# A vision-transformer tower with eight experts: half a step of the shared expert is put ahead of the top-two choice, logits of six tiles are made with the router weights stationary, and VectorE's steps in image 0 are reordered

## The chip, the core and the metric

The kernel runs on one core of a Trainium2 chip. The time is device microseconds (us) from launch to end of that core. TensorE (PE in the profile) multiplies matrices into PSUM; a PE row is one matmul, a PEld row the loading of its stationary operand. VectorE is DVE, ScalarE is ACT, GpSimd is POOL, and SyncE (SP) issues most transfers. Each engine takes its instructions in the order written in the program, and they wait for each other on semaphores (counters).

## The reference

Four images of 64 x 64 become 256 tokens of 192 features each, 1,024 tokens in all. They go through one attention block and one mixture of experts, with residuals:

```python
h = tok(x)                                  # three patch levels, fused by Wf
a = layernorm(h);  q, k, v = heads(a @ W_qkv.T)          # 12 heads of 64
h = h + concat(softmax(q @ k.T * 8) @ v) @ W_out.T
f = layernorm(h).reshape(1024, 192)
p, i = top_k(softmax(f @ Wr), 2);  p = p / p.sum(-1)     # 8 experts
# each expert takes its 320 best-scored tokens, by score
routed = scatter_add(weight * (silu(d @ w1) * (d @ w3)) @ w2)   # d: the expert's tokens
shared = (silu(f @ s1) * (f @ s3)) @ s2                  # all tokens
out = h + routed + shared
```

All is float32. Precise products are made from a rounded part ("hi") and a rest ("lo"): five matmuls for one product (`product`, L550 to L556).

## The kernel before, in words

The program is written out by hand, engine by engine; nothing is scheduled by a planner. The order of the lines in each engine's block is the order of its instructions.

**Tokens (to about 45 us).** Patches are gathered, turned and fused into `h`. Where TensorE would have nothing to do, `keep_busy` (L593) issues idle matmuls of 512 columns. `normalize` (L1534) makes the normalized rows `xn` of an image, `turn_x` (L713) transposes them, ScalarE rounds them (`xt_hi`), VectorE makes the rest (`xt_lo`). `split_wq` (L1401, L1406) makes the rests of the attention weights in pieces.

**Attention, image by image (to about 188 us).** The function `image` stands in each engine's block and runs over 12 heads. In head step `hd`, TensorE projects a pair of heads (`project_q`, `project_k`, products at L552 to L556), makes scores (L774), turns probabilities (L786) and multiplies them by the values (L802). ScalarE rounds the projections (L1198) and takes exponentials (L1214). VectorE makes the rests of q (`rest_q`, L1545) and k (`rest_k`, L1550), the maxima (`head_max`, L1554) and the normalization (`head_norm`, L1560 and L1562). All projections of an image share one PSUM bank, so `project_q` waits until the rest of the k before it has been read: `pe.wait_ge(k_ready, ...)`. In image 0, VectorE also works off a list of ten small steps, the inverse standard deviations (L1466 to L1475), a few per call of `tick`.

**Shared expert and choice of experts (188 to 252 us).** The shared expert has twelve steps n = 0 to 11 (512 tokens x 128 hidden features each). `shared_part(n, 0)` makes the gate and `shared_part(n, 1)` the up half of a step, five matmuls of 512 columns each; below they are called S n.0 and S n.1. ScalarE applies Silu to the gate half (L1296, `gate_ready`), VectorE multiplies the two (`shared_mul`, L1688, `hid_ready`); this multiplication is called mul n. A gate half needs a free PSUM bank, which stands as

```python
pe.wait_ge(hid_ready, n - 1)     # mul n-2 has been done
```

`logits` (L560 to L564) makes the router's logits tile by tile (128 tokens), with the tokens stationary and 8 columns moving. When the last tiles 6 and 7 are done, VectorE runs the top-two choice as a chain of small steps, with mul 1 and mul 2 between them (L1688 after the first and the second choice), until `topk_ready`. TensorE then turns the scores (L984), ScalarE copies them, and the ranking loop begins. It has 16 steps i = 2t + k (token tile t, choice k): TensorE puts rows of scores into PSUM (`score_rows(i)`, L991), VectorE counts who is ahead (L1785, L1786), and after both choices of a tile it computes the slots (`find_slots`) and does mul 5 + t. TensorE's queue in step i holds `score_rows(i)`, some counting matmuls (L1019), and one half of the shared expert. GpSimd scatters the tokens to their slots as they become known (L500).

After the loop come the down projections of the shared expert, one tile of 128 tokens each (`shared_tile`, L1006), whose sums VectorE adds to `h` (`add_shared`, L1758, `ys_read`). Between tiles 5 and 6, TensorE turns the first expert's tokens, which have come back from the slots (L1064).

**Experts (252 to 372 us).** Eight experts one after the other, each with twelve products and three down projections (L1093, L1097).

Of the kernel before, what the change touches and what calls it, by code (L numbers as in the profile page):

```python
# [66 lines left out]
def vit_tower(nc, ins, out):  # L67
    with ExitStack() as ctx:
# [159 lines left out]
        moments_1 = sem("moments_1")  # L228
        wq_hi_ready = sem("wq_hi_ready")
# [34 lines left out]
        logits_done = sem("logits_done")  # L264
        lsh_ready = sem("lsh_ready")
# [65 lines left out]
        OUT_BANK = (6, 4, 5, 7)  # L331
# [214 lines left out]
        def _(pe):  # L546
# [145 lines left out]
            keep_busy(1)  # L692
# [13 lines left out]
            keep_busy(2)  # L706


            def turn_x(b):
                pe.wait_ge(xn_ready, b + 1)  # L710
# [100 lines left out]
            turn_x(0)  # L811
            fuse(1, (1,))
            pe.wait_ge(wq_hi_ready, 2)
            def logits(tiles):
# [19 lines left out]
            def image(b, last, first=False):  # L834


                for hd in range(HEADS):
# [19 lines left out]
                    if hd == 3:  # L857

                        pe.wait_ge(v_ready, 4 * b + 1)
                        if first:  # L860
                            pe.wait_ge(wq_split, 4)
                        project_v(1, 0, 7)
# [18 lines left out]
                else:  # L881
# [41 lines left out]
            pe.wait_ge(wq_split, 3)  # L923
# [17 lines left out]
            def shared_part(n, half):  # L941
# [6 lines left out]
                elif half == 0:  # L948
                    pe.wait_ge(hid_ready, n - 1)
                    if n == NGAP:  # L950
                        pe.wait_ge(gate_ready, n)
                else:
# [12 lines left out]
            pe.wait_ge(x2_lo_ready, 3)  # L965
# [14 lines left out]

            pe.wait_ge(topk_ready, 1)
# [13 lines left out]
            shared_part(NGAP, 0)  # L995
# [27 lines left out]
            def shared_tile(t):  # L1023
# [4 lines left out]
                else:  # L1028
                    pe.wait_ge(ys_read, t - 3)
                shared_out(t, OUT_BANK[t % 4])  # L1030

            for i in range(2 * NT):
# [16 lines left out]
                part = i + 1  # L1049
# [56 lines left out]
            pe.wait_ge(ys_read, NT)  # L1106
# [14 lines left out]
        def _(sc):  # L1121
# [175 lines left out]

            silu(0, MSTEPS[0][1], SHARED_CHUNK)
# [53 lines left out]
        def _(vec):  # L1352
# [159 lines left out]
            run(moments_of(0))  # L1512
            vec.wait_ge(h_in, 2)
# [14 lines left out]
            def normalize(b):  # L1528
# [6 lines left out]
                x.then_inc(xn_ready, 1)  # L1535
# [30 lines left out]
            normalize(0)  # L1566
            vec.wait_ge(h_in, 4)
# [22 lines left out]
            split_wq(1, slice(2, 3))  # L1590
# [349 lines left out]
```

## Time and profile before

| what | us |
|---|---|
| three runs | 378.61, 379.15, 381.0 (median 379.15) |
| the profiled execution, its own time | 378.75 |
| its span, first to last instruction | 376.8 |
| TensorE busy in the span | 351.0 |
| VectorE busy in the span | 241.1 |
| ScalarE busy in the span | 172.7 |
| GpSimd busy in the span | 139.8 |

A busy engine does not bound the kernel in every stage. A wait is read from the row of the instruction that waited: the idle time before it and what released it stand in brackets at the row's end. Where two rows of one engine follow each other without a bracket, the difference of their starts is what the first one cost the engine.

### The profile page before, as it was taken

What the parts mean: (1) busy time and instruction counts of PE and PEld (TensorE: products, weight loads), DVE (VectorE), ACT (ScalarE), POOL (GpSimd) and SP (SyncE); (2) the same over time, 40 slices, a digit from 0 to 9 for tenths busy, and PEclk for the clock granted to TensorE, in tenths of its full rate; (3) what the DMA queues carried; (4) which work ended last, traced back from release to release, by engine and by line L of the source; (5) the groups of instructions that cost most, each with busy time, mean ns of one, the idle gap of its engine ahead of it and who ended that gap; (6) DMA issues with size and microseconds to landing.
All of it is one profiled execution on the core that took longest, in us unless ns stands there. A gap on an engine that the chain in (4) does not pass through costs nothing.

```text
span 376.8 us, 7404 instructions
## 1 busy us (share of the span) xinstructions
PE 351.0 (93%) x2575; PEld 300.2 (80%) x2575; DVE 241.1 (64%) x700; ACT 172.7 (46%) x463; POOL 139.8 (37%) x122
## 2 busy tenths in 40 slices
PE   0999998999999999999899999999999999999994
PEld 0667676778777877887577767999999999999984
DVE  1967799764985687567867699523456465474430
ACT  1164366885788588667634611013223332332321
POOL 7775013542561342000021055601553743735314
PEclk9999999999999999999999999999999999999999
DMA  7911900014363000000000012268518549354022
GB/s 204 306 12 14 387 2 3 0 24 143 145 201 155 0 0 0 3 1 2 0 2 1 0 57 84 84 169 350 128 32 263 186 109 291 130 160 90 7 21 26
DMA packets 14716, 35.72 MB, mean 95 GB/s; under 512 B 3488, under 2 KB 10256, under 8 KB 13408
## 3 DMA queue, kind: packets, MB, share of 16 engines
q1 hardware_dynamic: 8800, 24.93, 19.8%
q0 software_dynamic: 5888, 10.43, 11.1%
q8 instruction: 16, 0.26, 0.3%
q14 instruction: 12, 0.10, 0.1%
HBM read 27.63 MB, written 7.75 MB: 94 GB/s over the span
## 4 chain that ended last, share of the span: by engine, by line
PE 81%; DVE 11%; issue 3%; ACT 2%; DMA 2%; POOL 1%; SPq 0%; DVEq 0%; POOLq 0%; ACTq 0%
PE bank L552 8%; PE bank L1093 8%; PE bank L556 6%; PE bank L555 6%; PE bank L553 6%; PE bank L554 6%; PE bank L802 5%; PE bank L774 5%; PE bank L786 4%; PE bank L1006 4%; PE bank L904 4%; PE bank L1097 3%; PE bank L585 2%; DVE wins L1785 2%; DMA x<-in_x 2%
## 5 line engine op out<-in xcount | busy, mean ns | idle before, releaser
L1296 ACT ACTIVATE gate<-bank 128x320 f32<-128x320 f32 (+1 forms) x60 | 28.1, 469 | 68.2 <-PE bank L556 68.2
L1688 DVE TENSOR_TENSOR he<-gate,bank 128x320 f32<-128x320 f32 x48 | 23.4, 488 | 49.5 <-PE bank L556 49.5
L517 POOL DMA_INDIRECT out_tokens<-ye,wn x24 | 37.7, 1569 | 27.3 <-DVE ye L1825 9.5
L1214 ACT ACTIVATE prob<-bank,negmax 128x256 f32<-128x256 f32 x96 | 44.5, 473 | 4.4 <-DVE negmax L1554 4.4
L1554 DVE TENSOR_REDUCE negmax<-bank 128x2 f32<-128x512 f32 x48 | 32.8, 685 | 15.8 <-PE bank L774 15.5
L527 POOL TENSOR_SCALAR we<-raw 128x3072 fp32r<-128x3072 f32 x6 | 16.5, 2751 | 49.7 <-PE bank L556 43.5
L1093 PE MATMUL bank<-w2e,he 128*128 128x192 f32 x192 | 33.3, 330 | 0.0
L1562 DVE TENSOR_SCALAR prob<-prob,rinv 128x256 f32<-128x256 f32 x96 | 31.9, 374 | 1.7
L1093 PEld LDWEIGHTS bank<-w2e,he 128*128 128x128 f32 x192 | 31.0, 190 | 0.9
L552 PE MATMUL bank<-xd_hi,we 128*128 128x320 f32 x96 | 30.7, 320 | 0.4 <-DVE h L1758 0.4
L786 PE MATMUL bank<-ident,prob 128*128 128x128 f32 x192 | 29.1, 274 | 0.6 <-ACT prob_t L1223 0.6
L555 PE MATMUL bank<-xd_hi,we 128*128 128x320 f32 x96 | 29.6, 309 | 0.0
L553 PE MATMUL bank<-xd_lo,we 128*128 128x320 f32 x96 | 29.6, 309 | 0.0
L556 PE MATMUL bank<-xd_hi,we 128*128 128x320 f32 x96 | 29.6, 309 | 0.0
L554 PE MATMUL bank<-xd_lo,we 128*128 128x320 f32 x96 | 29.6, 309 | 0.0
L1223 ACT ACTIVATE prob_t<-bank 128x512 f32<-128x512 f32 x48 | 28.9, 602 | 0.6 <-PE bank L786 0.5
L417 POOL DMA_INDIRECT g<-in_x,idx_s x24 | 24.8, 1035 | 7.8 <-issue 7.0
L500 POOL DMA_INDIRECT slots_in<-xs,slot x16 | 15.9, 993 | 27.6 <-DVE slot L1777 23.7
L802 PE MATMUL bank<-prob_t,v 128*64 128x256 f32 x192 | 26.0, 392 | 0.1
L1331 ACT ACTIVATE ye<-bank,wn 128x192 f32<-128x192 f32 (+1 forms) x24 | 9.5, 394 | 32.9 <-PE bank L1093 26.6
L774 PE MATMUL bank<-ks,qs 64*128 64x256 f32 x288 | 23.4, 295 | 0.8 <-ACT prob L1214 0.6
L786 PEld LDWEIGHTS bank<-ident,prob 128*128 128x128 f32 x192 | 21.8, 140 | 2.7 <-issue 2.5
(274 smaller groups left out, 878.8 us busy)
## 6 DMA issues: line engine op xcount, KB each, us to landing
raw<-in_w SPq DMA_DIRECT2D x8, 1536.0 KB, 7.0
w2e<-in_w SPq DMA_DIRECT2D x6, 576.0 KB, 6.4
slots_in<-empty POOLq DMA_DIRECT2D x4, 645.0 KB, 4.1
xd<-slots_in SPq DMA_DIRECT2D x8, 258.0 KB, 6.6
raw<-in_w POOLq DMA_DIRECT2D x4, 384.0 KB, 3.5
w2e<-in_wqkv SPq DMA_DIRECT2D x1, 1152.0 KB
wq_rest<-in_wqkv SPq DMA_DIRECT2D x1, 1152.0 KB
w2e<-in_w POOLq DMA_DIRECT2D x2, 576.0 KB, 5.9
```

Of the source, the lines that this page charges most:

```text
L517: nc.gpsimd.indirect_dma_start(out=out, out_offset=bass.IndirectOffsetOnAxis(ap=wn[0:rows, par, s, 1:2].bitcast(I32), axis=0), in_=ye[0:ro ...
L552: mm(dst, w[:, 2], x_hi[:, 0], start=True, stop=False)
L553: mm(dst, w[:, 0], x_lo[:, 0], start=False, stop=False)
L554: mm(dst, w[:, 1], x_lo[:, 1], start=False, stop=False)
L555: mm(dst, w[:, 1], x_hi[:, 1], start=False, stop=False)
L556: return mm(dst, w[:, 0], x_hi[:, 0], start=False, stop=True)
L774: t = mm(bank[:, (2 * p + side) % 3, half * TOK:(half + 1) * TOK], qs[rows, at, q_part, cols], ks[rows, at, k_part], start=(i == 0), stop= ...
L786: t = nc.tensor.transpose(bank[:, 3, sh * TOK + half * P:sh * TOK + (half + 1) * P], prob[:, hd % 3, half, sh * P:(sh + 1) * P], ident[:])
L802: t = mm(bank[side * DH:(side + 1) * DH, 5, 0:TOK], v[:, sh, hd * DH:(hd + 1) * DH], prob_t[:, hd % 4, sh], start=(sh == 0), stop=(sh == 1))
L1093: t = mm(bank[:, bk, 0:D], he[:, m, s * P:(s + 1) * P], w2e[:, par, m], start=(m == 0), stop=(m == FM - 1))
L1214: last = fn(prob[:, at, half], bank[:, at, half * TOK:(half + 1) * TOK], ACT.Exp, bias=negmax[:, at, half:half + 1], accum_out=rowsum[:, a ...
L1554: nc.vector.tensor_reduce(negmax[:, hd % 3], bank[:, hd % 3, :].rearrange("p (h s) -> p h s", h=2), AX.X, ALU.max, negate=True).then_inc(m ...
```

## The change

1. **Prologue.** `keep_busy(1)` after the first fused half becomes `keep_busy(3)`, and the `keep_busy(2)` ahead of the first `turn_x` goes. VectorE signals each half of image 0's normalized rows (`xn_half_ready`), and TensorE turns the halves one by one. The last piece of `split_wq` is moved: its two instructions go from the start of image 0 to before the second token half and to after `normalize(0)`.
2. **Image 0 on VectorE.** `head_max(0, 3)` and `head_norm(0, 2)` are called ahead of head step 0, and the first `tick` calls are left out, so that the ten small steps come later.
3. **Logits.** The logits of tiles 0 to 5 are made in two products with the router weights stationary (512 and 256 tokens moving), after the last output projection of attention; ScalarE copies the 8 x 768 result, and six small transposes put it where the choice reads it. Tiles 6 and 7 stay as they were, but S 1.1 now stands ahead of them.
4. **Half a step ahead.** S 5.0 stands ahead of the wait for `topk_ready`, and in the ranking loop step i issues half number i + 2 in place of i + 1.
5. **Down projections.** Tiles 4 to 7 use the banks (4, 5, 6, 7) in place of (6, 4, 5, 7). The first expert's first product waits for six tiles to have been added (`ys_read`), its second for all eight.

```diff
+        OUT_BANK = (6, 4, 5, 7, 4, 5, 6, 7)          # was (6, 4, 5, 7)
...
             pe.wait_ge(units_picked, 4)
-            keep_busy(1)
+            keep_busy(3)
...
             fuse(1, (2, 3))
-            keep_busy(2)
...
-            turn_x(0)
+            for half in range(2):
+                pe.wait_ge(xn_half_ready, half + 1)
+                for c in range(KC):
+                    t = nc.tensor.transpose(bank[:, 6, c * TOK + half * P:c * TOK + (half + 1) * P], xn[:, half, c * P:(c + 1) * P], ident[:])
+            t.then_inc(xt_done, 1)
...
+            def logits_ahead():
+                for first, end in ((0, 512), (512, AHEAD_TOKENS)):
+                    x = product(bank[0:EXPERTS, 2 + first // 512, 0:end - first], wr, x2_hi[:, :, first:end], x2_lo[:, :, first:end])
+                x.then_inc(logits_ahead_done, 1)
+
+            def turn_logits():
+                pe.wait_ge(logits_ahead_copied, 1)
+                for t in range(AHEAD_TOKENS // P):
+                    nc.tensor.transpose(bank[:, 0, t * EXPERTS:(t + 1) * EXPERTS], ahead_logits[:, t * P:(t + 1) * P], ident[0:EXPERTS, 0:EXPERTS])
...
-                    pe.wait_ge(x2_lo_ready, 2)
-                    logits((0, 1))
                     pe.wait_ge(o_ready, PAIRS * B)
                     project_out_part(0, 4, (PAIRS - 1,)).then_inc(oproj_done, 1)
                     project_out_part(1, 7, (PAIRS - 1,)).then_inc(oproj_done, 1)
+                    pe.wait_ge(x2_lo_ready, 3)
+                    logits_ahead()
...
             shared_part(0, 0)
-            logits((2, 3))
             shared_part(0, 1)
-            logits((4, 5))
+            turn_logits()
+            shared_part(1, 0)
             pe.wait_ge(resid_done, NT)
             turn_x2(3)
-            shared_part(1, 0)
+            shared_part(1, 1)
             pe.wait_ge(x2_lo_ready, 4)
             logits((6, 7)).then_inc(logits_done, 1)
-            shared_part(1, 1)
             for n in range(2, NGAP):
                 shared_hidden(n)
+            shared_part(NGAP, 0)
             pe.wait_ge(topk_ready, 1)
...
-            shared_part(NGAP, 0)
+            shared_part(NGAP, 1)
...
-                part = i + 1
+                part = i + 2
...
                 for m in range(FM):
+                    if m == 1 and isinstance(e, int) and e == 0:
+                        pe.wait_ge(ys_read, NT)
...
-            pe.wait_ge(ys_read, NT)
+            pe.wait_ge(ys_read, NT - 2)
...
+            sc.wait_ge(logits_ahead_done, 1)
+            fn(ahead_logits, bank[0:EXPERTS, 2:4, :]..., ACT.Copy).then_inc(logits_ahead_copied, 1)
             silu(0, MSTEPS[0][1], SHARED_CHUNK)
...
+                if first:
+                    head_max(0, 3)
+                    head_norm(0, 2)
                 for hd in range(HEADS):
-                    if 0 < hd < HEADS - 2:
+                    if (1 if first else 0) < hd < HEADS - 2:
                         head_max(b, hd + 2)
...
-                    tick(2)
-                    if 0 < hd < HEADS - 1:
+                    tick(0 if first and hd < 2 else 2)
+                    if (1 if first else 0) < hd < HEADS - 1:
                         head_norm(b, hd + 1)
...
-                    tick(1)
+                    tick(0 if first and hd < 2 else 1)
...
-                    tick(3 if hd < 3 else last)
+                    tick(0 if first and hd == 0 else 3 if hd < 3 else last)
```

Three places show what the written order now gives. The words in brackets are the semaphores that an instruction waits for; line numbers after the change differ by some tens.

**VectorE in image 0, around the rest of the fourth k** (`ks`, the last row before; ninth row after; `qs` is the rest of the fourth q, `negmax` a maximum, `prob` a normalization, `ve`, `rstd`, `nt`, `hv` the small steps). Before:

```order
L1545 SCALAR_TENSOR_TENSOR qs<-bank,qs 128x256 [waits q_hi_ready]
L1469 TENSOR_TENSOR nt<-rstd 128x6 [waits dve_step]
L1470 SCALAR_TENSOR_TENSOR nt<-nt,ve 128x6 [waits dve_step]
L1471 SCALAR_TENSOR_TENSOR rstd<-nt,rstd 128x6 [waits dve_step]
L1554 TENSOR_REDUCE negmax<-bank 128x2 [waits scores_done_odd]
L1472 TENSOR_TENSOR nt<-rstd 128x6 [waits dve_step]
L1473 SCALAR_TENSOR_TENSOR nt<-nt,ve 128x6 [waits dve_step]
L1560 RECIPROCAL rinv<-rowsum 128x2 [waits exp_done]
L1562 TENSOR_SCALAR prob<-prob,rinv 128x256 [waits dve_step]
L1562 TENSOR_SCALAR prob<-prob,rinv 128x256
L1474 SCALAR_TENSOR_TENSOR hv<-nt 128x6 [waits dve_step]
L1550 TENSOR_TENSOR ks<-bank,ks 128x256 [waits k_hi_ready]
```

After:

```order
L1589 TENSOR_SCALAR prob<-prob,rinv 128x256
L1572 SCALAR_TENSOR_TENSOR qs<-bank,qs 128x256 [waits q_hi_ready]
L1577 TENSOR_TENSOR ks<-bank,ks 128x256 [waits k_hi_ready]
L1581 TENSOR_REDUCE negmax<-bank 128x2 [waits scores_done_odd]
L1587 RECIPROCAL rinv<-rowsum 128x2 [waits exp_done]
L1589 TENSOR_SCALAR prob<-prob,rinv 128x256 [waits dve_step]
L1589 TENSOR_SCALAR prob<-prob,rinv 128x256
L1572 SCALAR_TENSOR_TENSOR qs<-bank,qs 128x256 [waits q_hi_ready]
L1577 TENSOR_TENSOR ks<-bank,ks 128x256 [waits k_hi_ready]
L1489 TENSOR_SCALAR ve<-mv 128x6 [waits dve_step]
L1490 TENSOR_SCALAR rstd<-ve 128x6 [waits dve_step]
L1491 TENSOR_SCALAR rstd<-rstd 128x6 [waits dve_step]
```

The rest of k stood behind eight small steps, a maximum and a normalization since the rest of q; now it follows the rest of q at once, and the small steps come behind it.

**TensorE around the wait for the top-two choice** (`x_hi,ws` and `x_lo,ws` rows are the halves of the shared expert, five rows each; `score` and `oh` rows the turning of the scores). Before, from the last row of S 4.1:

```order
L556 MATMUL bank<-x_hi,ws 128x512
L984 MATMUL bank<-ident,score 40x128 [waits topk_ready]
L984 MATMUL bank<-ident,score 40x128 x7
L984 MATMUL bank<-ident,oh 40x128 x8
L552 MATMUL bank<-x_hi,ws 128x512 [waits gate_ready,hid_ready]
L553 MATMUL bank<-x_lo,ws 128x512
L554 MATMUL bank<-x_lo,ws 128x512
L555 MATMUL bank<-x_hi,ws 128x512
L556 MATMUL bank<-x_hi,ws 128x512
```

After, from the start of S 5.0:

```order
L559 MATMUL bank<-x_hi,ws 128x512 [waits gate_ready]
L560 MATMUL bank<-x_lo,ws 128x512
L561 MATMUL bank<-x_lo,ws 128x512
L562 MATMUL bank<-x_hi,ws 128x512
L563 MATMUL bank<-x_hi,ws 128x512
L1003 MATMUL bank<-ident,score 40x128 [waits topk_ready]
L1003 MATMUL bank<-ident,score 40x128 x7
L1003 MATMUL bank<-ident,oh 40x128 x8
L559 MATMUL bank<-x_hi,ws 128x512 [waits hid_ready,gate_ready]
```

Before, the turning followed S 4.1; now the five matmuls of S 5.0 stand between them, and S 5.1 follows where S 5.0 followed.

**TensorE in the ranking loop, steps 2 and 3** (`sc_t,oh_t` rows are `score_rows`, two for each step here; `noh,wins` rows are counting). Before, from `score_rows(2)` through S 6.1 and `score_rows(3)` to the first matmul of S 7.0:

```order
L991 MATMUL bank<-sc_t,oh_t 128x384 [waits rank_read]
L991 MATMUL bank<-sc_t,oh_t 128x512
L552 MATMUL bank<-x_hi,ws 128x512 [waits gate_ready]
L553 MATMUL bank<-x_lo,ws 128x512
L554 MATMUL bank<-x_lo,ws 128x512
L555 MATMUL bank<-x_hi,ws 128x512
L556 MATMUL bank<-x_hi,ws 128x512
L991 MATMUL bank<-sc_t,oh_t 128x384 [waits rank_read]
L991 MATMUL bank<-sc_t,oh_t 128x512
L1019 MATMUL bank<-noh,wins_0 128x8
L1019 MATMUL bank<-noh,wins_1 128x8
L552 MATMUL bank<-x_hi,ws 128x512 [waits hid_ready]
```

After, the same stretch:

```order
L1010 MATMUL bank<-sc_t,oh_t 128x384 [waits rank_read]
L1010 MATMUL bank<-sc_t,oh_t 128x512
L559 MATMUL bank<-x_hi,ws 128x512 [waits hid_ready]
L560 MATMUL bank<-x_lo,ws 128x512
L561 MATMUL bank<-x_lo,ws 128x512
L562 MATMUL bank<-x_hi,ws 128x512
L563 MATMUL bank<-x_hi,ws 128x512
L1010 MATMUL bank<-sc_t,oh_t 128x384 [waits rank_read]
L1010 MATMUL bank<-sc_t,oh_t 128x512
L1038 MATMUL bank<-noh,wins_0 128x8
L1038 MATMUL bank<-noh,wins_1 128x8
L559 MATMUL bank<-x_hi,ws 128x512 [waits gate_ready]
```

Between the two `score_rows` stood a half that waits for ScalarE (`gate_ready`); now a half stands there that waits for VectorE's multiplication (`hid_ready`), and the half that waits for ScalarE comes behind.

## Rows read from the trace of the kernel before

**Rows 1.** the page, part 1: busy us, share of the span, instructions

```profile
PE 351.0 (93%) x2575; PEld 300.2 (80%) x2575; DVE 241.1 (64%) x700; ACT 172.7 (46%) x463; POOL 139.8 (37%) x122
```

**Rows 2.** by stretch: length, busy us of PE, PEld, DVE, ACT, POOL; clock; DMA

```profile
45.00:66.00 21.00, 18.04 (x147) 15.18 (x148) 19.73 (x59) 13.35 (x45) 4.62 (x5) 1.00 0.07 28
...
208.00:240.00 32.00, 30.45 (x197) 24.12 (x195) 28.36 (x115) 8.91 (x12) 13.81 (x14) 1.00 0.15 54
...
376.00:377.00 1.00, 0.00 (x0) 0.00 (x0) 0.00 (x0) 0.00 (x0) 0.00 (x0) 0.50 0.00 0
```

**Rows 3.** timeline of PE, end of prologue: start us, duration, instruction

```profile
43.13 0.76 PE L593 MATMUL bank<-x_hi 128*128 128x512 f32 x2
43.73 0.60 PE L713 MATMUL bank<-ident,xn 128*128 128x128 f32 x4
```

**Rows 4.** timeline of DVE, start of image 0

```profile
54.93 0.55 DVE L1401 TENSOR_TENSOR wq<-w2e,wq 128x384 fp32r<-128x384 f32 x1
...
56.57 0.42 DVE L1545 SCALAR_TENSOR_TENSOR qs<-bank,qs 128x256 fp32r<-128x256 f32 x1
...
59.05 0.42 DVE L1550 TENSOR_TENSOR ks<-bank,ks 128x256 fp32r<-128x256 f32 x1
```

**Rows 5.** timeline of PE, image 0: fifth project_q and fifth project_k

```profile
59.52 0.39 PE L552 MATMUL bank<-xt_hi,wq 128*128 128x256 f32 x1 [1.88 <-DVE ks L1550]
...
61.76 0.39 PE L552 MATMUL bank<-xt_hi,wq 128*128 128x256 f32 x1
```

**Rows 6.** timeline of PE, logits to the turning of the scores

```profile
188.63 0.27 PE L560 MATMUL bank<-wr,x_hi 128*128 128x8 f32 x1
...
189.77 0.90 PE L904 MATMUL bank<-wo,ot 128*128 128x192 f32 x4
...
195.63 0.63 PE L918 MATMUL bank<-ident,xs 128*128 128x128 f32 x4
...
202.71 0.51 PE L552 MATMUL bank<-x_hi,ws 128*128 128x512 f32 x1 [0.19 <-DVE hs L1688]
...
207.46 1.03 PE L984 MATMUL bank<-ident,score 128*40 128x128 f32 x8
```

**Rows 7.** timeline of DVE, choice: mul 1, and the last step

```profile
201.97 0.69 DVE L1688 TENSOR_TENSOR hs<-gate,bank 128x512 f32<-128x512 f32 x1
...
207.09 0.22 DVE L1746 SCALAR_TENSOR_TENSOR score<-rt 128x64 f32<-128x64 f32 x1
```

**Rows 8.** timeline of DVE, ranking loop: mul 5, counts 2, 3, 10, 11

```profile
216.60 0.69 DVE L1688 TENSOR_TENSOR hs<-gate,bank 128x512 f32<-128x512 f32 x1
217.21 1.15 DVE L1785 TENSOR_SCALAR_CACHE_REDUCE wins<-bank,xs 128x896 bf16<-128x896 f32 x1
...
218.55 1.15 DVE L1785 TENSOR_SCALAR_CACHE_REDUCE wins<-bank,xs 128x896 bf16<-128x896 f32 x1
...
231.85 0.61 DVE L1785 TENSOR_SCALAR_CACHE_REDUCE wins<-bank,xs 128x384 bf16<-128x384 f32 x1
...
232.66 0.62 DVE L1785 TENSOR_SCALAR_CACHE_REDUCE wins<-bank,xs 128x384 bf16<-128x384 f32 x1
```

**Rows 9.** timeline of PE, ranking loop: score_rows 3, S 8.0, score_rows 6, 11

```profile
216.98 0.58 PE L991 MATMUL bank<-sc_t,oh_t 128*128 128x384 f32 x2
...
221.40 0.50 PE L552 MATMUL bank<-x_hi,ws 128*128 128x512 f32 x1 [0.49 <-DVE hs L1688]
...
222.67 0.56 PE L991 MATMUL bank<-sc_t,oh_t 128*128 128x128 f32 x2
...
231.64 0.34 PE L991 MATMUL bank<-sc_t,oh_t 128*128 128x384 f32 x1
```

**Rows 10.** DVE and PE: mul 11, tiles 1 to 5, the first expert

```profile
236.95 0.69 DVE L1688 TENSOR_TENSOR hs<-gate,bank 128x512 f32<-128x512 f32 x1
...
237.70 10.01 PE L1006 MATMUL bank<-w2s,hs 128*128 128x192 f32 x60
...
252.71 0.42 PE L552 MATMUL bank<-xd_hi,we 128*128 128x320 f32 x1 [0.45 <-DVE h L1758]
```

More of the change, by code:

```diff
@@ L228, in vit_tower @@
         moments_1 = sem("moments_1")
+        xn_half_ready = sem("xn_half_ready")
         wq_hi_ready = sem("wq_hi_ready")
@@ L264, in vit_tower @@
         logits_done = sem("logits_done")
+        logits_ahead_done = sem("logits_ahead_done")
+        logits_ahead_copied = sem("logits_ahead_copied")
         lsh_ready = sem("lsh_ready")
@@ L328, in vit_tower @@
         COUNT_BANK = (None, 7, 7, 7, 7, 0, 2, 0)
-        OUT_BANK = (6, 4, 5, 7)
+        AHEAD_TOKENS = (B - 1) * TOK
+        ahead_logits = hs[0:EXPERTS, FM - 1, 0:AHEAD_TOKENS]
+        OUT_BANK = (6, 4, 5, 7, 4, 5, 6, 7)
         def proj_bank(b, p, n):
@@ L705, in _ @@
             fuse(1, (2, 3))
-            keep_busy(2)
             def turn_x(b):
-                pe.wait_ge(xn_ready, b + 1)
+                pe.wait_ge(xn_ready, b)
                 for c in range(KC):
@@ L920, in turn_x2 @@
                 t.then_inc(x2t_done, 1)
-            pe.wait_ge(wq_split, 3)
+            pe.wait_ge(wq_split, 4)
             image(0, False, first=True)
@@ L948, in shared_part @@
                 elif half == 0:
-                    pe.wait_ge(hid_ready, n - 1)
                     if n == NGAP:
                         pe.wait_ge(gate_ready, n)
+                    else:
+                        pe.wait_ge(hid_ready, n - 1)
                 else:
@@ L1028, in shared_tile @@
                 else:
-                    pe.wait_ge(ys_read, t - 3)
-                shared_out(t, OUT_BANK[t % 4])
+                    pe.wait_ge(ys_read, 1 + OUT_BANK.index(OUT_BANK[t]))
+                shared_out(t, OUT_BANK[t])
             for i in range(2 * NT):
@@ L1512, in _ @@
             run(moments_of(0))
+            split_wq_0(1, slice(2, 3))
             vec.wait_ge(h_in, 2)
@@ L1534, in normalize @@
                         x = ts(xn[:, half, to], h[:, bass.ds(t, 1), cols].rearrange("p o d -> p (o d)"), m, r, ALU.subtract, ALU.mult)
-                x.then_inc(xn_ready, 1)
+                    if isinstance(b, int) and b == 0:
+                        x.then_inc(xn_half_ready, 1)
+                if not (isinstance(b, int) and b == 0):
+                    x.then_inc(xn_ready, 1)
             def rest_x(b):
@@ L1566, in _ @@
             normalize(0)
+            split_wq_1(1, slice(2, 3))
             vec.wait_ge(h_in, 4)
@@ L1589, in _ @@
             rest_k(0, 2)
-            split_wq(1, slice(2, 3))
             def add_heads(b, half, bk):
@@ L1603, in image @@
                     chain.extend(inv_std(mv, 2, NT - 2))
+                if first:
+                    head_max(0, 3)
+                    head_norm(0, 2)
                 for hd in range(HEADS):
-                    if 0 < hd < HEADS - 2:
+                    if (1 if first else 0) < hd < HEADS - 2:
                         head_max(b, hd + 2)
-                    elif hd and not last:
+                    elif hd > 1 and not last:
                         head_max(b + 1, hd + 2 - HEADS)
@@ L1610, in image @@
                         rest_x(b + 1)
-                    tick(2)
-                    if 0 < hd < HEADS - 1:
+                    tick(0 if first and hd < 2 else 2)
+                    if (1 if first else 0) < hd < HEADS - 1:
                         head_norm(b, hd + 1)
-                    elif hd and not last:
+                    elif hd > 1 and not last:
                         head_norm(b + 1, 0)
-                    tick(1)
+                    tick(0 if first and hd < 2 else 1)
                     if hd < 2 * AHEAD:
@@ L1792, in _ @@
             for t in range(NT - 2):
-                add_shared(t, OUT_BANK[t % 4])
+                add_shared(t, OUT_BANK[t])
             def rest_slots(e):
@@ L1845, in _ @@
             for t in range(NT - 2, NT):
-                add_shared(t, OUT_BANK[t % 4])
+                add_shared(t, OUT_BANK[t])
             expert(0, 0, splits=False)
```

4 lines of the change are left out of this document (1 added, 3 removed).

## The prediction

> **What bounds the kernel now.** I read the page's busy times first. TensorE is busy for 351.0 us of the 376.8 us span, VectorE for 241.1 [rows 1]. So TensorE is the engine to look at, and time can be won only where it idles or does what it need not. The division into stretches comes next: it shows two places where VectorE is nearly as full as the stretch is long, 19.73 of 21 us at the start of image 0 and 28.36 of 32 us in the ranking loop [rows 2]. There a TensorE that runs ahead meets VectorE, and the order of the instructions decides who waits. Last I read the timelines of TensorE and VectorE in the places that the change touches, looking at the brackets. The longest idle time of TensorE after its start is 1.88 us in image 0, where the fifth `project_q` waits for the rest of a k [rows 5]. In the stretch from the logits to the turning of the scores the brackets are small: 0.19 us ahead of S 3.0 [rows 6]. `topk_ready` is set by the step at 207.09 (0.22 us long), and TensorE, coming from S 4.1, begins to turn the scores at 207.46 [rows 6, 7]. Both arrive together: there is no gap ahead of that wait to be filled. In the ranking loop VectorE runs without a pause from one count to the next (216.60 to 217.21 to 218.55, and still 231.85 to 232.66 [rows 8]), while TensorE waits a little for mul 6 ahead of S 8.0 (0.49 us [rows 9]). Mul 11 ends at 236.95 + 0.69 = 237.64, and the down projections of tiles 1 to 5, which need it, start at 237.70 [rows 10]. The end of the loop on VectorE thus sets when the rest of the kernel goes on.
>
> **The change part by part.** The sum is made on the profiled execution, 378.75 us with its span of 376.8; it lies 0.4 below the median of the runs, 379.15.
>
> *Prologue: 0.* The two idle matmuls that go held back the first turning: they start at 43.13, the turning at 43.73 [rows 3], so their removal and the halves together free about 0.5 us. The two that come stand ahead of a turning whose result everything in this stretch waits for; at 0.6 us for two (the same two rows) at most, they take about as much back. I take 0, with ends of -0.5 and +0.5. The moved piece of `split_wq`, two instructions of 0.55 each [rows 4], fills idle time of VectorE ahead of two waits for token tiles; if that cover is gone, it costs 1.1 there and is still won back in image 0.
>
> *Image 0: -1.8.* In image 0 the rest of the fourth q is taken at 56.57, that of the fourth k at 59.05 [rows 4]: eight small steps, a maximum and a normalization lie between. Now the k follows the q at once. The wait of 1.88 [rows 5] ends. What is late next is the rest of the fifth q, which now has the small steps ahead of it: `project_k`, 61.76 before [rows 5], waits for it. VectorE has lost the 1.1 us piece and runs earlier by that; counting its steps on from there I put the fifth `project_k` at about 60.0, which is 1.8 earlier. Bounds: nothing, and 1.9. VectorE has 1.3 us of idle time in that stretch [rows 2] and less after it, so I take the value near the row of the wait; the rest of attention follows TensorE.
>
> *Logits: +0.3.* Ten of these matmuls take 189.77 - 188.63 = 1.14 us [rows 6]; thirty go, 3.4 us. The new products cost as much as 1.5 halves of the shared expert. Four halves take 207.46 - 202.71 = 4.75, so 1.19 each [rows 6], and the new products 1.8. Six transposes with 8 columns are not in the trace: between nothing and six of the small matmuls above, 6 x 0.114 = 0.7; I take 0.6, because they too load full stationary operands. The Trainium skill ("TensorE: Matmul & The Clock Gate", section "Wait — 56ns, not 53.3ns?") gives a floor of about 25 ns between small matmuls, by which the six would cost 0.15 and the whole forecast be 0.4 lower; the rows' 114 ns for as few columns speaks against it. That is 1 us less work, but the choice does not begin earlier: S 1.1 (1.19) now stands ahead of the logits of tiles 6 and 7, and the turning of these two tiles (`turn_x2(3)`, 195.63 [rows 6]) gets S 1.0 ahead of it. From the last output projection, which now has to wait for ScalarE's last copy (I take 189.3, between the two first rows of [rows 6]), I add 0.7 + 1.8 + two halves 2.4 + 0.6 + one half 1.2 and come to 196.0, later by 0.3. The end of the logits follows by copies that are unchanged. Bounds -0.3 and +0.5.
>
> *S 5.0 ahead of the choice: +1.2.* S 3.0 waits for mul 1, which stands in VectorE's chain after the first choice (201.97 [rows 7]). S 3.0 began 0.05 after mul 1's end, and will again: as one half fewer lies between the logits and it, TensorE idles there for over 1 us more. From S 3.0 on four halves led to the turning of the scores at the moment that `topk_ready` came; now five do. Behind the turning are queued ScalarE's copies, the first `score_rows`, and through them all of VectorE's loop. So the loop starts later by one half. Bounds 0 and 1.3.
>
> *The ranking loop: +4.1.* Here the change adds a wait at a worse place. Half S 7.0, which waits for mul 5, now stands in step 2 ahead of `score_rows(3)`; so do S 8.0 to S 11.0 in steps 4, 6, 8, 10. Before, the half there waited only for ScalarE. VectorE needs `score_rows(3)` for its second count. After mul 5 VectorE does count 2 in 218.55 - 217.21 = 1.34. TensorE meanwhile starts S 7.0 0.05 after mul's end, needs 222.67 - 221.40 = 1.27 for a half after a wait, then 0.58 for `score_rows(3)` [rows 9]; VectorE starts some 0.04 later. From mul's end that is 1.94, against 1.26 at which VectorE is free (its next instruction starts 0.08 before the recorded end of mul: 216.60 + 0.69 against 217.21 [rows 8]). So VectorE stalls for 0.68. As counts shrink the stall grows: in step 10 the count takes 232.66 - 231.85 = 0.81 and the rows 0.34 [rows 8, 9], and the stall is 1.27 + 0.05 + 0.34 + 0.04 - 0.73 = 0.97. Five such places, 0.83 in the mean: 4.1. Bounds: 0, if VectorE had other work there, and 4.9, five of the largest. GpSimd's scatters, the transfers back and tiles 1 to 5, all behind VectorE's loop, move with it.
>
> *Down projections and the first expert: -0.5.* The wait of 0.45 for VectorE's last two additions [rows 10] and the restart of the pipeline behind it go, since the first product needs other banks. Bounds -0.55 and 0.
>
> Sum: 0 - 1.8 + 0.3 + 1.2 + 4.1 - 0.5 = +3.3. On 378.75 that is 382.05; I predict **382.1 us**, 0.8% above the median. About 1% (3.8 us: below 375.4, above 382.9) is what a measurement of this kernel can tell from no change.
>
> **The rivals.** *The half step is free* (0.12). The loop would not stall and the choice not be delayed, because TensorE alone sets the pace from 190 to 250; its 30.45 of 32 us [rows 2] speak for it. Then the last two positive terms go: 378.75 - 1.8 + 0.3 - 0.5 = 376.8, and with the loop's small waits such as the 0.49 also gone some 375.5. Against it speaks the queue: `score_rows` cannot pass a waiting half. *The gain in image 0 is lost* (0.15). VectorE is the bound there (19.73 of 21 us [rows 2]); the wait of 1.88 would come back ahead of the fifth `project_k` or in the next head. It decides if VectorE reaches the rest of the fifth q no earlier than 61.7, by then the place at which `project_k` started before. Then the sum is +5.1 or, with half a microsecond kept, +4.6: 383.4 to 383.9, slower. *The clock falls* (0.02). TensorE will idle for over 1 us in five places of the loop. The granted clock stands at 1.00, the 2.4 GHz level, in the stretches with idle times of up to 1.88, and is 0.50, the 1.2 GHz level, only at the end, after TensorE's last work [rows 2]. At the lower level the loop's twelve halves of 1.19 would double: +14, 396. The Trainium skill (the same page, section "Part 1: The HAM clock gate") says that idleness brings the lower level and activity releases it; the rows' 1.00 bears it out only in the sense that waits this short have not done so.
>
> **The numbers.** The forecast has 0.71, with a range of its own of 380.0 to 383.6, in which half the loop's stalls, or the upper bounds of logits and S 5.0, have room. The whole range, 377.5 to 383.9, leaves out most of the first rival, the clock, and a little at the top. Faster by over 1%: the lower half of the first rival, 0.05. Slower by over 1%: the second rival and a fifth of the forecast, with the clock 0.31. Within 1%: 0.64.
>
> **What would show it.** In the profile after: the fifth `project_q` of image 0 without a bracket, the fifth `project_k` near 60; S 3.0 with an idle time of over 1 us, released by VectorE's multiplication; the turning of the scores a full half after the last step of the choice; in the loop, gate halves S 7.0 to S 11.0 with brackets of about 1.3 each, and on VectorE, counts 3, 5, 7, 9, 11 with brackets of 0.7 to 1.0, released by `score_rows`; no bracket at the first expert's first product. The prediction is wrong if the counts keep following each other without brackets, or if mul 5 to mul 9 stand earlier relative to `score_rows` than the order says.

## The result: slower by half a per cent, and the profile after

The changed kernel takes 382.39 us (median of 7 runs, 381.05 to 384.04), the kernel before 379.98 beside it (7 runs, 378.61 to 381.27). The ratio is 1.0055, with a 95% interval of 1.003 to 1.008: slower, by less than the 1% that I had called no change. I had predicted 382.1, in a range of 377.5 to 383.9. The profiled execution after took 382.39, its span is 380.5; that of before 378.75 and 376.8. One thing has to be known to read the medians: about half of the executions of the kernel before take some 2.3 us longer, at a lower mean clock of TensorE (last section), so that its median lies 1.2 us above its profile, and the traces show the mechanism better than the medians.

The busy times [rows 1] have hardly moved. The page, part 1, of the changed kernel:

```profile
PE 351.4 (92%) x2561; PEld 298.4 (78%) x2561; DVE 242.0 (64%) x700; ACT 173.4 (46%) x464; POOL 138.7 (36%) x122
```

By stretch, as in [rows 2] (length, then busy us of PE, PEld, DVE, ACT, POOL, then clock and DMA):

```profile
45.00:66.00 21.00, 19.85 (x161) 16.37 (x161) 19.91 (x60) 14.38 (x48) 4.64 (x5) 1.00 0.03 10
208.00:240.00 32.00, 25.86 (x156) 18.98 (x155) 23.81 (x88) 8.91 (x12) 10.36 (x11) 1.00 0.12 41
```

TensorE works 1.8 us more in the first stretch than before (19.85 for 18.04) and 4.6 us less in the second (25.86 for 30.45). In the first stretch a wait has gone, in the second others came. Timeline of TensorE at the places of [rows 5, 6, 9, 10]:

```profile
58.15 0.38 PE L559 MATMUL bank<-xt_hi,wq 128*128 128x256 f32 x1
...
60.40 0.39 PE L559 MATMUL bank<-xt_hi,wq 128*128 128x256 f32 x1
...
188.85 0.53 PE L559 MATMUL bank<-x_hi,wr 128*8 128x512 f32 x1
...
190.74 0.39 PE L559 MATMUL bank<-x_hi,ws 128*128 128x512 f32 x1
...
193.14 0.53 PE L833 MATMUL bank<-ident,hs 8*128 8x8 f32 x6
193.60 0.50 PE L559 MATMUL bank<-x_hi,ws 128*128 128x512 f32 x1
...
201.91 0.50 PE L559 MATMUL bank<-x_hi,ws 128*128 128x512 f32 x1 [1.33 <-DVE hs L1718]
...
206.66 0.40 PE L559 MATMUL bank<-x_hi,ws 128*128 128x512 f32 x1
...
207.82 1.03 PE L1003 MATMUL bank<-ident,score 128*40 128x128 f32 x8
...
217.71 0.50 PE L559 MATMUL bank<-x_hi,ws 128*128 128x512 f32 x1 [1.35 <-DVE hs L1718]
...
235.53 0.50 PE L559 MATMUL bank<-x_hi,ws 128*128 128x512 f32 x1 [0.62 <-DVE hs L1718]
...
242.21 10.02 PE L1025 MATMUL bank<-w2s,hs 128*128 128x192 f32 x60
...
256.49 0.44 PE L559 MATMUL bank<-xd_hi,we 128*128 128x320 f32 x1
```

The fifth `project_q` and `project_k` (58.15, 60.40) have no bracket. S 3.0 waits for 1.33 us (201.91). S 5.0 runs from 206.66 to 207.82, and only then the scores are turned. In the loop, S 7.0 (217.71) to S 11.0 (235.53) wait for VectorE's multiplication. The first expert's product (256.49) waits for nothing. On VectorE, the rows that answer to [rows 7, 8, 10]: mul 1, the last step of the choice, mul 5, counts 2, 3 and 11, mul 11:

```profile
201.17 0.69 DVE L1718 TENSOR_TENSOR hs<-gate,bank 128x512 f32<-128x512 f32 x1
...
206.29 0.22 DVE L1776 SCALAR_TENSOR_TENSOR score<-rt 128x64 f32<-128x64 f32 x1
...
216.97 0.69 DVE L1718 TENSOR_TENSOR hs<-gate,bank 128x512 f32<-128x512 f32 x1
217.58 1.14 DVE L1815 TENSOR_SCALAR_CACHE_REDUCE wins<-bank,xs 128x896 bf16<-128x896 f32 x1
...
219.60 1.15 DVE L1815 TENSOR_SCALAR_CACHE_REDUCE wins<-bank,xs 128x896 bf16<-128x896 f32 x1 [0.60 <-PE bank L1010]
...
237.18 0.62 DVE L1815 TENSOR_SCALAR_CACHE_REDUCE wins<-bank,xs 128x384 bf16<-128x384 f32 x1 [0.89 <-PE bank L1010]
...
241.47 0.69 DVE L1718 TENSOR_TENSOR hs<-gate,bank 128x512 f32<-128x512 f32 x1
```

The turning (207.82) comes 1.3 us after the choice's last step was done, where it had come at once [rows 6, 7]. Counts 3 and 11 now wait for `score_rows`; before, count followed count [rows 8].

The first turning of normalized rows comes at a slightly different time in each execution. So I set the starts against it (43.73 before [rows 3], 44.27 after). In this table, each entry is a start in the timeline less that of the first turning, in us; the kernels of the experiments below stand beside the two:

| kernel | last values of attention | choice begins | scores turned | tiles 1 to 5 begin | first expert |
|---|---|---|---|---|---|
| before | 143.89 | 155.26 | 163.73 | 193.97 | 208.98 |
| after | 142.30 | 153.93 | 163.55 | 197.94 | 212.22 |
| half step alone | 143.92 | 155.29 | 164.93 | 199.34 | 214.37 |
| image 0 alone | 142.27 | 153.64 | 162.10 | 192.35 | 207.37 |
| logits alone | 143.91 | 155.51 | 163.98 | 194.24 | 209.25 |
| image 0 and end | 142.30 | 153.67 | 162.16 | 192.40 | 206.67 |
| after, half step undone | 142.30 | 153.92 | 162.40 | 192.63 | 206.91 |
| after, loop undone | 142.32 | 153.95 | 163.58 | 193.91 | 208.40 |
| after, mul first | 142.28 | 153.91 | 163.54 | 193.53 | 208.94 |
| after, half step undone, turning early | 142.38 | 153.27 | 161.74 | 191.99 | 206.55 |

From the first expert on the two take the same time: from its start 124.0 us of the span remain in the kernel after and 124.1 before.

### The profile page after: what moved, and what is told of

The parts are those of the page before. It is cut to its first block, busy times and chain, and to the rows that moved or that the text cites. A ratio compares the mean times of both kernels' runs of the same rounds, so it can differ in the third digit from the quotient of the medians.

```text
span 380.5 us, 7374 instructions
## 1 busy us (share of the span) xinstructions
PE 351.4 (92%) x2561; PEld 298.4 (78%) x2561; DVE 242.0 (64%) x700; ACT 173.4 (46%) x464; POOL 138.7 (36%) x122
## 4 chain that ended last, share of the span: by engine, by line
PE 82%; DVE 10%; issue 3%; ACT 2%; DMA 1%; POOL 1%; SPq 0%; DVEq 0%; POOLq 0%; ACTq 0%
PE bank L559 8%; PE bank L1114 8%; PE bank L560 6%; PE bank L563 6%; PE bank L562 6%; PE bank L561 6%; PE bank L808 5%; PE bank L780 5%; PE bank L792 5%; PE bank L1025 4%; PE bank L923 4%; PE bank L1118 3%; PE bank L592 2%; DVE wins L1815 2%; DMA x<-in_x 1%
## 5 line engine op out<-in xcount | busy, mean ns | idle before, releaser
L424 POOL DMA_INDIRECT g<-in_x,idx_s x24 | 23.7, 986 | 7.9 <-issue 7.0
```

## The experiments

Each was timed in five rounds beside the kernel before, unless something else is said; times are medians, and the ratio is to that kernel, with its 95% interval.

**The half step undone.** To the changed kernel:

```diff
-            shared_part(NGAP, 0)
             pe.wait_ge(topk_ready, 1)
...
-            shared_part(NGAP, 1)
+            shared_part(NGAP, 0)
...
-                part = i + 2
+                part = i + 1
```

> The changed kernel with the half step undone: S 5.0 stands behind the turning of the scores again and step i of the ranking loop issues half i + 1; image 0, logits and the end stay changed. Theory (TensorE's queue: a half that waits for VectorE stands ahead of rows that VectorE needs): 1.2 of S 5.0 and 4.1 of the loop come back, 382.4 - 5.3 = 377.1, ratio to before 0.992; the turning of the scores starts within 0.3 us of the choice's end, and counts 3, 5, 7, 9, 11 have no bracket. Rival (the half step is free, and the time was lost elsewhere, in the logits or the end): 382, ratio 1.005, and the loop is as long as now.

Measured: 376.47 us, ratio 0.991 (0.988 to 0.994). The last step of the choice on VectorE, and the turning on TensorE:

```profile
204.99 0.22 DVE L1775 SCALAR_TENSOR_TENSOR score<-rt 128x64 f32<-128x64 f32 x1
```

```profile
205.35 1.03 PE L1002 MATMUL bank<-ident,score 128*40 128x128 f32 x8
```

Turning follows choice again. VectorE's waits for `score_rows` in all (us, times, longest), in the changed kernel and then in this one:

```profile
DVE wins L1815 <- PE bank L1010: 5.8, 7, 1.2
```

```profile
DVE wins L1814 <- PE bank L1009: 2.0, 2, 1.1
```

Five waits have gone; the two that stay are those for the first two rows, as before. By the table the first expert comes 212.22 - 206.91 = 5.31 earlier. The half step is the loss, and the rest of the change taken together is a gain.

**The loop undone, S 5.0 still ahead.** To the changed kernel:

```diff
-                part = i + 2
-                if NGAP + part // 2 < len(MSTEPS):
+                part = i + 1
+                if i and NGAP + part // 2 < len(MSTEPS):
```

> The changed kernel with the loop alone put back: S 5.0 and S 5.1 stay where they are, step 0 of the loop issues no half and step i from 1 on issues half i + 1. Theory: the loop's stalls go (counts 3 to 11 without brackets of 0.6 and more), the choice still ends over 1 us ahead of the turning; 382.4 - 4.1 = 378.3, ratio 0.996. Rival (S 5.0 ahead of the choice is the whole loss, the loop only shows it): 381.5 to 382.5, with the brackets still there in another place.

Measured: 377.96 us, ratio 0.996 (0.993 to 0.998). VectorE's waits for `score_rows`:

```profile
DVE wins L1815 <- PE bank L1010: 2.1, 2, 1.2
```

The five waits are gone, and the turning of the scores is as late as in the changed kernel (163.58 in the table). This kernel differs from that of the first experiment only in S 5.0 and S 5.1, each one place earlier: 1.18 at the turning, 1.28 at the tiles, 1.49 at the first expert.

**VectorE's multiplication first.** The changed kernel with TensorE's queue as it is:

```diff
-                    find_slots(t)
                     shared_mul()
+                    find_slots(t)
```

> The changed kernel with nothing moved on TensorE; on VectorE, mul 5 + t goes ahead of the small steps of find_slots(t) in place of behind them. Theory: S 7.0 to S 11.0 start as soon as the multiplication is done, and the rows behind them are ready 1.7 to 1.9 us later; VectorE then has find_slots (0.6 to 0.9) and a count (1.26 to 0.73) to do, so the five stalls of 0.6 to 0.9 shrink to 0.2 or less: 382.4 - 3.5 = 378.9, ratio 0.997. Rival (TensorE's own work in the loop is the bound): the stalls stay, 382. Second rival: the slots, now 0.6 later for each tile, delay GpSimd's scatters and TensorE waits for the first expert's tokens: 379.5 to 380.5.

Measured: 378.56 us, ratio 0.997 (0.995 to 1.000). Mul 5 with counts 2 and 3 on VectorE, S 7.0 and `score_rows(3)` on TensorE:

```profile
215.39 0.68 DVE L1718 TENSOR_TENSOR hs<-gate,bank 128x512 f32<-128x512 f32 x1
...
216.54 1.14 DVE L1815 TENSOR_SCALAR_CACHE_REDUCE wins<-bank,xs 128x896 bf16<-128x896 f32 x1
...
217.99 1.15 DVE L1815 TENSOR_SCALAR_CACHE_REDUCE wins<-bank,xs 128x896 bf16<-128x896 f32 x1
```

```profile
216.12 0.50 PE L559 MATMUL bank<-x_hi,ws 128*128 128x512 f32 x1 [0.67 <-DVE hs L1718]
...
217.38 0.57 PE L1010 MATMUL bank<-sc_t,oh_t 128*128 128x384 f32 x2
```

No count from 2 on has a bracket; TensorE still waits 0.67 to 0.22 at S 7.0 to S 10.0, but the rows behind come in time. The same halves stand in the same places of TensorE's queue; only what they wait for is ready earlier, and the stalls are gone. So it is neither the half ahead nor TensorE's work in the loop that costs, but a half that waits for VectorE with `score_rows` behind it. The tiles begin 4.4 us earlier than in the changed kernel, but the second rival came in part as well. Timeline of TensorE behind the tiles:

```profile
247.85 0.85 PE L1083 MATMUL bank<-ident,xd 128*128 128x128 f32 x6 [0.96 <-DMA xd<-slots_in]
```

The slots are known later, and TensorE waits 0.96 us for the first expert's tokens: of 4.4 us, 3.3 reach the expert. Even so the half ahead is no gain: with the half step undone the first expert comes another 2.03 earlier (206.91 for 208.94).

**The half step alone**, on the kernel before: the lines of the first experiment, the other way round, and S 5.0 no longer waits for a multiplication (`hid_ready`), as in the changed kernel.

> The kernel before with one part of the change: S 5.0 ahead of the choice's result, and half i + 2 in step i of the loop. Theory: the two losses stand by themselves, 1.2 + 4.1 = +5.3: 385.3, ratio 1.014; the turning of the scores starts 1.2 us behind the choice's last step and five counts have brackets of 0.6 to 0.9. Rival (they need the new place of S 1.1, which makes S 3.0 wait 1.33 us): with S 1.1 behind the logits, S 5.0 costs nothing and only the loop shows, +4.1, ratio 1.011.

Measured: 385.42 us, ratio 1.014 (1.011 to 1.017). The table gives 1.20 at the turning and 5.39 at the first expert. S 3.0 and the turning on TensorE, and mul 1 and the choice's last step on VectorE:

```profile
202.16 0.51 PE L552 MATMUL bank<-x_hi,ws 128*128 128x512 f32 x1 [0.18 <-DVE hs L1690]
...
208.07 1.04 PE L986 MATMUL bank<-ident,score 128*40 128x128 f32 x8
```

```profile
201.42 0.69 DVE L1690 TENSOR_TENSOR hs<-gate,bank 128x512 f32<-128x512 f32 x1
...
206.55 0.22 DVE L1748 SCALAR_TENSOR_TENSOR score<-rt 128x64 f32<-128x64 f32 x1
```

S 3.0 waits 0.18 us only, and S 5.0 costs the same 1.2. The long wait of S 3.0 in the changed kernel is therefore not what makes S 5.0 late: S 3.0 starts 0.05 after mul 1's end in either case, and from there five halves are longer than the rest of the choice, four just as long. The six executions lie between 383.5 and 386.6 us, and their clocks do not tell them apart; the trace is that of the lowest, and where the others take longer is not known.

**Image 0 alone**, on the kernel before: VectorE's order and the moved piece of `split_wq`.

```diff
+                if first:
+                    head_max(0, 3)
+                    head_norm(0, 2)
                 for hd in range(HEADS):
...
-                    tick(2)
+                    tick(0 if first and hd < 2 else 2)
```

> The kernel before with one part of the change: VectorE's order in image 0, with the moved piece of the weights' rests. Theory: the wait of 1.88 us ahead of the fifth project_q goes and 1.6 to 1.9 us of it reach the end, since TensorE paces the rest of attention: 378.3, ratio to before 0.995 to 0.996. Rival (the gain is given back within attention, by waits for VectorE in later heads): ratio 1.000.

Measured: 377.16 us, ratio 0.993 (0.991 to 0.996). By the table 1.62 us are won by the end of attention, and 1.61 at the first expert.

**The logits alone**, on the kernel before: the part of the diff on logits, with its order of S 0.0 to S 1.1.

> The kernel before with one part of the change: the logits of tiles 0 to 5 with the router weights stationary, and the order of S 0.0 to S 1.1 that goes with it. Theory: one us less of matmuls but a choice that starts 0.3 later, because of S 1.0 ahead of the turning of tiles 6 and 7: +0.3, ratio 1.000 to 1.002; S 3.0 waits over 1 us for mul 1. Rival (TensorE's work counts, not the choice's start): -1.0, ratio 0.997.

Measured: 379.07 us, ratio 0.998 (0.996 to 1.001), which includes no change. By the table the choice begins 0.25 later and the first expert comes 0.27 later.

**Image 0 and the end**, on the kernel before: the two lines above and the part on `OUT_BANK` and `ys_read`.

> The kernel before with two parts of the change: VectorE's order in image 0, and the banks and waits of the down projections and of the first expert; logits tile by tile, nothing ahead of the choice, the old prologue. Theory: -1.7 - 0.5 = -2.2, 377.8, ratio 0.994, and no bracket at the first expert's first product: as fast as the changed kernel with the half step undone, within 0.5 us. Rival (the new logits were a gain of 1 us once the half step is away): 0.5 to 1 us slower than that kernel, with a choice that starts later after the last output projection.

Measured: 376.63 us, ratio 0.990 (0.988 to 0.993). The table shows 2.31 us at the first expert, 0.70 of them against image 0 alone. It is as fast as the changed kernel with the half step undone (206.67 and 206.91): the new logits were no gain.

**The half step undone, the last turning early.**

```diff
             turn_logits()
-            shared_part(1, 0)
             pe.wait_ge(resid_done, NT)
             turn_x2(3)
-            shared_part(1, 1)
+            shared_part(1, 0)
             pe.wait_ge(x2_lo_ready, 4)
             logits((6, 7)).then_inc(logits_done, 1)
+            shared_part(1, 1)
```

> As u_half, and in addition the turning of tiles 6 and 7 (turn_x2(3)) goes ahead of S 1.0, and S 1.1 behind the logits of these tiles. Theory (the choice is a chain on VectorE that starts with these logits and nothing else paces what follows): turn_x2(3) starts at 194.0 in place of 194.87, logits and choice come 0.9 earlier, and the halves behind fill the time up to the end of the choice: 377.1 - 0.9 = 376.2, ratio 0.990. Rival (TensorE is the bound from 188 to 250, so that its new idle time of some 0.8 ahead of the logits is lost): 377.1 to 377.9.

Measured: 376.2 us, ratio 0.990 (0.986 to 0.993), the fastest of all, though not to be told from the other two at 0.990 and 0.991. TensorE's timeline:

```profile
193.72 0.63 PE L937 MATMUL bank<-ident,xs 128*128 128x128 f32 x4 [0.44 <-DVE xs L1682]
...
200.80 0.50 PE L559 MATMUL bank<-x_hi,ws 128*128 128x512 f32 x1 [0.17 <-DVE hs L1717]
```

The choice comes 0.65 earlier in place of 0.9, since `turn_x2(3)` has to wait for its rows, and 0.36 of that reaches the first expert. The first expert's tokens are turned 202.10 - 191.99 = 10.11 behind the start of the tiles, 9.85 with the half step merely undone (202.48 - 192.63). Ahead of the turning the loading of weights idles for 0.36 us. That it waits there for the tokens on their way back from the slots is likely but not shown: the profile names no releaser.

**The wait of image 0 filled**, on the kernel before:

```diff
+                    if first and hd == 2:
+                        pe.wait_ge(v_ready, 1)
+                        for _ in range(15):
+                            mm(bank[:, 7, 0:TOK], xt_hi[:, 0, 0:P], xt_hi[:, 0], start=True, stop=True)
```

> The kernel before with 15 idle matmuls of 256 columns (15 x 0.116 = 1.74 us) ahead of the fifth project_q of image 0, where TensorE otherwise waits for 1.88 us; nothing else is changed. Open is why the timed gain of image 0's order (2.5 us, interval 1.4 to 3.5) is larger than the 1.6 us that the two traces show. Of 42 executions of the kernel before, 17 have a mean granted clock of 0.998 to 0.999 and take 378.2 to 379.2 us, 25 one of 0.989 to 0.995 and take 380.0 to 381.4. Theory: it is this wait that costs the clock in part of the executions; with TensorE busy in it, all executions have 0.996 or more and take 378.2 to 379.2, ratio to before 0.995 to 0.997. Rival (the clock is lost elsewhere): the two groups stay, ratio 1.000.

Measured: 378.99 us, ratio 1.000 (0.997 to 1.002). The idle matmuls fill the wait:

```profile
57.62 2.06 PE L845 MATMUL bank<-xt_hi 128*128 128x256 f32 x15
```

They cost nothing: the turning of the scores, the tiles and the first expert begin as in the first row of the table. Of 12 executions 9 have a mean clock of 0.998 or more (378.55 to 379.64 us), none lies between 0.993 and 0.995, and 3 at 0.985 to 0.992. The theory's ratio did not come, partly because 10 of the 17 executions of the kernel before beside it had the full clock, and 9 of 12 cannot be told from that; the three low ones speak against "all". So this run settles neither the theory nor its rival.

**The kernel before, profiled twice more** (one execution each):

> The kernel before itself, once more with a profile, to see the granted clock by stretch. Theory: if the mean is 0.995 or less, a stretch of some 4 us behind the 1.88 us wait of image 0 (60 to 64) shows the 1.2 GHz level. Rival: the level is lower elsewhere, at the start (before 45) or in the experts.

> As the run before it: the kernel before with a profile. Theory: a mean clock of 0.995 or less goes with the 1.2 GHz level behind the wait of image 0. Rival: with a stretch elsewhere.

Measured: 381.54 us at a mean clock of 0.994, and 379.66 at 0.999. The first by stretch (columns as above, the clock is the third from the end):

```profile
58.00:60.00 2.00, 0.57 (x10) 0.37 (x8) 1.86 (x11) 0.96 (x5) 0.00 (x0) 1.00 0.00 0
60.00:62.00 2.00, 1.54 (x7) 1.54 (x8) 1.96 (x7) 0.62 (x3) 0.83 (x1) 0.57 0.02 4
62.00:64.00 2.00, 2.00 (x12) 1.08 (x10) 1.87 (x6) 1.72 (x6) 0.83 (x1) 0.57 0.00 0
64.00:66.00 2.00, 2.00 (x17) 1.83 (x14) 0.61 (x3) 1.32 (x5) 1.28 (x1) 1.00 0.00 0
```

its TensorE there, and behind it the last of these rows in the profile of before:

```profile
60.46 0.58 PE L552 MATMUL bank<-xt_hi,wq 128*128 128x256 f32 x1 [1.89 <-DVE ks L1550]
60.84 0.41 PE L553 MATMUL bank<-xt_lo,wq 128*128 128x256 f32 x1
```

```profile
59.74 0.28 PE L553 MATMUL bank<-xt_lo,wq 128*128 128x256 f32 x1
```

The theory's place is right: from 60 to 64, at the end of the wait and behind it, the granted clock is near the lower level of 1.2 GHz, and a matmul takes 0.41 us where it took 0.28 in the profile of before. Taken in finer stretches the clock is 1.00 up to 60.2, 0.50 from 60.4 to 63.5 and 1.00 again from 63.8, so it fell just before the end of the wait, in which TensorE had idled since 58.57. The first expert begins 210.41 behind the first turning in place of 208.98: the low stretch costs 1.4 us. The rest of the 2.3 by which the span is longer (379.1 for 376.8) lies ahead of the first turning, which comes 0.9 later (44.67). The second profile, with the full clock, shows no such stretch.

## Why the prediction was right, step by step

| step | predicted | in the changed kernel | by itself |
|---|---|---|---|
| prologue | 0 | 0 within 0.1 | not tried alone |
| image 0 | -1.8 | -1.59 | -1.62 |
| logits | +0.3 | +0.26 | +0.23 |
| S 5.0 ahead of the choice | +1.2 | +1.15 | +1.17 |
| ranking loop | +4.1 | +4.15 | +4.17 |
| tiles and first expert | -0.5 | -0.73 | -0.74 |
| sum | +3.3 | +3.24 | |

The last two columns come from the differences between neighbouring columns of the first table, less the same of the kernel before (the loop: 197.94 - 163.55 less 193.97 - 163.73); "by itself" is read from the kernels with image 0, the logits, the half step, and image 0 and end.

*Prologue.* The first turning began at 43.80 in the mean of eight profiles with the old order on TensorE (43.14 to 44.67; in two of them, those with image 0 changed, the piece of `split_wq` is moved), and at 43.62 in that of five with the new one (42.95 to 44.27). The changed kernel's own 0.54 us is spread, not cost: it has arisen by the products below, ahead of the changed instructions. Before, and after:

```profile
20.28 1.15 PE L612 MATMUL bank<-w2t,x2t 96*64 96x64 f32 x16
```

```profile
20.85 1.15 PE L619 MATMUL bank<-w2t,x2t 96*64 96x64 f32 x16
...
44.27 0.60 PE L820 MATMUL bank<-ident,xn 128*128 128x128 f32 x4
```

From these products to the first turning it takes 23.43 to 23.46 us in the eight profiles and 23.42 to 23.58 in the five. So the 0 stands within some 0.1 us for the edits as a whole; what each of them does was not tried.

*Image 0.* The wait went, and the fifth `project_k` came at 60.40 - 44.27 = 16.13 for 18.03 before: 1.9, not 1.8. But 0.3 of it was lost again at the turning of image 1's rows, and 1.6 reached the end. What TensorE waits for there was not tried.

*Logits.* The products took 190.74 - 188.85 = 1.89 (I had 1.8); the six transposes 193.60 - 193.14 = 0.46 (I had 0.6, between nothing and 0.7). That is 77 ns each. My reason for 0.6 was wrong in part: the row shows operands of 8 x 128, not full ones. The Trainium skill ("TensorE: Matmul & The Clock Gate", section "Wait — 56ns, not 53.3ns?") gives a floor of about 25 ns between small matmuls; this trace stays well above it with 8 columns.

*S 5.0 and the loop.* Both steps held, mechanism and size; the experiments on TensorE's side and on VectorE's side both took the loop's part away. Two sizes inside it were off. I had TensorE's waits at about 1.3 each; they are 1.35, 1.23, 1.06, 0.97 and 0.62. From one of these halves to the next it takes 4.74, 4.53, 4.40 and 4.15 us, as VectorE's counts shrink; less the waits, TensorE is occupied for 3.4 to 3.5 us of each round, so the wait is what shrinks. And VectorE's brackets are 0.60 to 0.89 in place of 0.68 to 0.97, 0.08 less each: in a bracket the idle time begins at the recorded end of the instruction before, while neighbours without a wait overlap by about that much (count 2 starts 0.08 before the end of mul 5). What is lost is bracket plus overlap, 3.76 (the five brackets' sum) + 5 x 0.08 = 4.16.

*Tiles and first expert.* The wait was 0.45, and 0.28 more went with it, where I had given the restart behind it 0.05. The whole 0.74 lies between the turning of the first expert's tokens and the expert (5.17 before, 4.43 after); in the rows after, the expert's first matmul starts 0.30 before the recorded end of the last tile's, where before it started 0.45 behind it.

*The rivals.* "The half step is free" fell with the first experiment, "the gain in image 0 is lost" with the fifth. "The clock falls" was wrong for the loop: with waits of up to 1.35 us the rows of the changed kernel stay at 1.00. But my sentence that waits as short as 1.88 had not brought the lower level was wrong: one profile of the kernel before showed none, another does.

*What was luck.* The steps agree with the traces, which say +3.24, but that the median of 382.39 lies so close to 382.1 is in part the base of my sum. I added to the profiled execution, 378.75, which had the full clock; the median of the same kernel in the timing beside the change was 379.98. The sum has no term for the clock that about half of the executions of the kernel before lose and the changed kernel mostly does not, and the medians differ by 2.4 us, not by 3.3.

## What to carry to other kernels

Work put ahead of a wait is only free if the engine would otherwise idle there for as long (S 5.0 found no such gap and cost its 1.2), and if it does not itself wait for the engine that wants what stands behind it; price it by who is queued behind, from the end of the thing waited for to the first row that the other engine needs. If two engines hand work to and fro, move the producer's step forward (here the multiplication) before moving the consumer's, and look at what then comes late next (here the slots). Judge a saved wait by how much of it arrives two stages later, not by the bracket that went.

## What the runs showed of the hardware

TensorE's clock can fall at the 1.88 us wait in image 0: in one of three profiles of the kernel before it fell just before the wait's end. That the wait is the cause is likely, since the low group below is all but gone with the new order, but not shown, since filling the wait left 3 of 12 executions low. Over three sets of runs the kernel before had a mean granted clock of 0.998 to 0.999 in 27 executions (378.11 to 379.23 us, median 378.47) and of 0.989 to 0.995 in 32 (380.00 to 381.43, median 380.81). The profile at 0.994 has 1.4 us of its loss in the four microseconds at and behind that wait, and 0.9 ahead of the first turning. There TensorE's 512-column matmuls take 0.63 us each until 15.5, in the profile of before only until 14.0, and 0.40 from then on, though the granted clock reads 1.00 in both. Whether the other low executions divide their 2.3 us in the same way is open.

With the new order of image 0 no execution of "image 0 alone" or "image 0 and end" lies between 0.989 and 0.995, and of all 57 executions with that order one does (0.992, 376.77 us, in the experiment with the last turning early). The timed gain of "image 0 alone", 2.5 us, has an interval of 1.4 to 3.5 and so does not tell itself from the 1.6 of the traces. Its six executions at 0.996 and more (median 376.95) are 1.7 us faster than those of the kernel before beside it at 0.998 and more (378.61), as the traces say; the rest comes, as far as the clocks show, from the low group of the kernel before. Against the median of 378.47 alone, the changed kernel's six executions at 0.996 and more (median 382.16) are 3.7 us slower, near the 3.2 of the traces. Seven executions of kernels with the new order have 0.987 or 0.988 and take about 2 us more; none of them was profiled, and where they lose it stays open.
